# First feed-forward's guest: the product of values and keys written to an SBUF buffer and scanned from there

## The edit

`outer` writes its result to a new SBUF buffer `kv` with two slots instead of back into the PSUM bank, and frees the bank itself. `scan` reads the slot in SBUF and no longer frees the bank; it counts `scanned`, for which `weigh`, the `outer` two units later and the `scan` of the same column in the second half wait.

```diff
+        self.kv = s.sb("g_kv", [P, 2, HALF])
...
-        self.z_copied, self.opened, self.outered = (s.count(n) for n in ("g_z_copied", "g_opened", "g_outered"))
+        self.z_copied, self.opened, self.scanned = (s.count(n) for n in ("g_z_copied", "g_opened", "g_scanned"))
...
     def weigh(self, pool, w):
         h, m = divmod(w, HD)
-        self.wait_freed(pool, "unit", w)
+        pool.wait_ge(self.scanned.sem, self.scanned.at(w))
...
     def outer(self, dve, w):
         h, m = divmod(w, HD)
-        kv = self.bank("unit", w)[:, :]
         if m == 0:
             self.wait_freed(dve, "input", 4 * h)
         self.wait_filled(dve, "unit", w)
-        dve.scalar_tensor_tensor(kv, kv, self.t.bsv_large[:, m:m + 1], self.k_sb[:, HALVES[h]], ALU.add,
-                                 ALU.mult).then_inc(self.outered.sem, 1)
+        if w >= 2:
+            dve.wait_ge(self.scanned.sem, self.scanned.at(w - 2))
+        self.free(dve.scalar_tensor_tensor(self.kv[:, w % 2, :], self.bank("unit", w)[:, :],
+                                           self.t.bsv_large[:, m:m + 1], self.k_sb[:, HALVES[h]], ALU.add, ALU.mult),
+                  "unit", w)
 
     def scan(self, dve, w):
         h, m = divmod(w, HD)
         if m == 0:
             dve.wait_ge(self.opened.sem, self.opened.at(h))
-        dve.wait_ge(self.outered.sem, self.outered.at(w))
+        self.wait_freed(dve, "unit", w)
         if h:
-            self.wait_freed(dve, "unit", w - HD)
+            dve.wait_ge(self.scanned.sem, self.scanned.at(w - HD))
             dve.wait_ge(self.weighed.sem, self.weighed.at(w - HD))
-        self.free(dve.tensor_tensor_scan(self.mem[:, m, :], self.g_sb[:, HALVES[h]], self.bank("unit", w)[:, :],
-                                         self.mem[:, m, HALF - 1:HALF] if h else 0.0, ALU.mult, ALU.add), "unit", w)
+        dve.tensor_tensor_scan(self.mem[:, m, :], self.g_sb[:, HALVES[h]], self.kv[:, w % 2, :],
+                               self.mem[:, m, HALF - 1:HALF] if h else 0.0, ALU.mult,
+                               ALU.add).then_inc(self.scanned.sem, 1)
```

## What the kernel has to compute

```python
def step(M, inp):
    g_t, k_t, v_t, q_t = inp
    M = g_t[..., None, None] * M + k_t[..., None] * v_t[..., None, :]
    h = jnp.einsum('bhd,bhde->bhe', q_t, M)
    return (M, h)
```

## The kernel as it stood

| | |
|---|---|
| median of 3 runs | 1221.02 us (1220.72 to 1222.3) |
| profiled execution, its own time | 1215.49 us |
| span in the profile | 1213.6 us |
| busy: TensorE / ScalarE / VectorE / GpSimd | 1048.9 / 935.1 / 799.2 / 370.0 us |
| units of the guest in the first network | 16, from 431.3 to about 489 us |

### Its profile

The page is one execution under the profiler, slowest core; times in us unless marked ns, Lnnn a source line. Parts: engine busy times, 40 slices in busy tenths (PEclk is TensorE's granted clock), DMA queues, the critical chain, the costliest instruction groups (busy, mean ns, idle before and its releaser), DMA issues.

```text
span 1213.6 us, 15841 instructions
## 1 busy us (share of the span) xinstructions
PE 1048.9 (86%) x5850; PEld 370.4 (31%) x5850; DVE 799.2 (66%) x1184; ACT 935.1 (77%) x888; POOL 370.0 (30%) x254
## 2 busy tenths in 40 slices
PE   6767787777687999869998999889998899899997
PEld 3223333333233444412231222222222222234443
DVE  6789999999567589734654756446654543265665
ACT  7776565657166775759889998898988999987886
POOL 5129986768222055220330023100340000001110
PEclk9969999999799999979998999999998999999999
DMA  3001110111011001010101111010110111101111
GB/s 121 0 18 53 52 35 35 35 35 36 2 34 35 18 19 35 1 36 9 24 22 27 27 27 26 10 32 18 23 28 12 42 26 27 47 7 35 44 61 35
DMA packets 24206, 36.71 MB, mean 30 GB/s; under 512 B 7362, under 2 KB 11970, under 8 KB 24130
## 3 DMA queue, kind: packets, MB, share of 16 engines
q1 hardware_dynamic: 24130, 35.71, 10.8%
HBM read 16.82 MB, written 6.29 MB: 19 GB/s over the span
## 4 chain that ended last, share of the span: by engine, by line
PE 38%; ACT 9%; issue 5%; DVE 2%; SPq 1%; POOL 1%; DMA 1%; ACTq 0%; DVEq 0%; POOLq 0%
PE score_o_ps L1677 13%; ACT att_prob L1881 8%; PE score_s_ps L1662 7%; PE ffn_h_ps L159 5%; PE ffn_o_ps L159 5%; PE att_b_ps L1711 4%; PE att_b_ps L1764 1%; SPq L2168 1%; PE att_b_ps L1750 1%; PE score_o_ps L1689 1%; DMA att_k_st<-hv_part 1%; PE att_b_ps L1773 0%; DVE att_den L1929 0%; PE att_b_ps L814 0%; ACT L1881 0%
## 5 line engine op out<-in xcount | busy, mean ns | idle before, releaser
L1881 ACT ACTIVATE att_prob<-score_s_ps 128x1536 f32<-128x1536 f32 (+1 forms) x410 | 477.8, 1240 | 56.2 <-PE score_s_ps L1662 53.5
L1677 PE MATMUL score_o_ps<-att_prob,att_va 128*32 128x512 f32 x2048 | 278.6, 617 | 0.0
L1662 PE MATMUL score_s_ps<-att_q_st,att_k_st 32*128 32x512 f16 x1024 | 156.8, 393 | 43.8 <-ACT att_prob L1881 31.3
L770 POOL TENSOR_TENSOR scan_hc<-scan_state,scan_c_rep 128x1024 f32<-128x1024 f32 x64 | 152.4, 2402 | 67.9 <-DVE scan_state L714 67.7
L714 DVE TENSOR_TENSOR_SCAN scan_state<-scan_decay,scan_drive_ps 128x1024 f32<-128x1024 f32 x64 | 142.8, 2269 | 0.0
L149 PE MATMUL scan_y_ps<-scan_hc,all_ident 128*128 128x512 f32 x256 | 127.3, 622 | 11.4 <-DVE scan_y_sb L733 6.5
L690 ACT ACTIVATE scan_c_rep<-scan_c_ps 128x1024 f32<-128x1024 f32 x64 | 65.4, 1022 | 81.4 <-PE scan_c_ps L149 81.3
L1009 DVE SCALAR_TENSOR_TENSOR ffn_hid_lo<-ffn_hid,ffn_share,ffn_hid_hi 128x1024 f16<-128x1024 f32 x64 | 83.7, 1309 | 59.6 <-ACT ffn_hid_hi L992 59.4
L1624 POOL TENSOR_TENSOR guest_qm<-guest_mem,guest_q_sb 128x512 f32<-128x512 f32 x48 | 61.3, 1280 | 189.6 <-DVE guest_mem L1996 170.8
L1662 PEld LDWEIGHTS score_s_ps<-att_q_st,att_k_st 32*128 32x128 f16 x1024 | 37.3, 91 | 256.3 <-ACT att_prob L1881 185.5
L988 ACT ACTIVATE ffn_hid<-ffn_h_ps,ffn_be 128x1024 f32<-128x1024 f32 x64 | 71.2, 1113 | 34.8 <-PE ffn_h_ps L159 33.7
(11 more groups left out here) (276 smaller groups left out, 1571.4 us busy)
## 6 DMA issues: line engine op xcount, KB each, us to landing
ffn_w_sel<-w_split SPq DMA_DIRECT2D x16, 512.0 KB, 3.2
w_split<-scan_w_parts SPq DMA_DIRECT2D x8, 512.0 KB, 2.9
att_q_st<-hv_part SPq DMA_DIRECT2D x64, 64.0 KB, 2.1
att_k_st<-hv_part SPq DMA_DIRECT2D x64, 64.0 KB, 2.1
pre_x_half<-in_x SPq DMA_DIRECT2D x8, 256.0 KB, 4.9
scan_w_raw<-in_w1e SPq DMA_DIRECT2D x8, 256.0 KB, 3.3
scan_w_raw<-in_w2e SPq DMA_DIRECT2D x8, 256.0 KB, 3.5
out<-ffn_tok SPq DMA_DIRECT2D x8, 256.0 KB, 2.3
```

The costliest lines, as they stand in the source:

```text
L770: pool.tensor_tensor(hc[:, n % 4, :], state[:, k % 3, :], c_rep[:, n % 4, :], ALU.mult).then_inc(weighed.sem, 1)
L1662: last = pe.matmul(s_ps[e % 2][:, k, :], k_st[rows, g % 2, kc * P:(kc + 1) * P], q_st[rows, g % 2, HALVES[half]], start=True, stop=True)
L1677: last = pe.matmul(o_ps[half][32 * j:32 * j + 32, :], va[:, g % 2, kc, j, :], prob[:, (GH * v + j) % RING, :], start=kc == 0, stop=kc == K ...
L1881: act.activation(prob[:, first % RING:first % RING + k, :], s_ps[e % 2][:, 0:k, :], ACT.Exp).then_inc(exped.sem, 1)
```

## A guess before measuring

VectorE and TensorE were both taken as nearly full where the change acts. The terms, -1.5 + 0.06 + 0.5, summed to about -0.9 us, giving 1220.1 us, with a range of 1218.6 to 1222.0.

## Measured

About level: a run takes 0.38% more time than it did.

The changed kernel took 1223.39 us (median of 12 runs, 1219.99 to 1225.74) against 1220.17 us of the kernel before, run beside it: 1.0038 of it in the comparison of all runs, with a 95% interval of 1.0023 to 1.0053. That is slower by about 4.6 us (2.8 to 6.5), where 0.9 us of gain was forecast; the two medians themselves are 3.2 us apart, which lies inside that interval. A single run of either kernel moves by several microseconds, and the two profiled executions differ by 6.2 us before the changed code is reached: they came to the first multiply of the guest at 431.3 and 437.5 us. So the stages are compared by their own length here, from their own starts.

A forecast was written before the change was run, and what follows sets the result against it.

The forecast's parts named there:

- The term for the scans that meet GpSimd: Guest's scans on VectorE, now reading from SBUF: three or four meet GpSimd at +0.16 us each, 0.5 us lost in all.
- The opposite case: Eight second-half scans meet GpSimd at about +0.5 us: 4 us against 1.5 gained, about 1223.6 us; over 0.2% slower had 0.07.
- the gain from the earlier release: Bank freed 1.28 us earlier, at the multiply's end: TensorE's 2.1 us of waits can go, about 1.5 us gained.
- nothing changes outside the guest's units: Outside the guest nothing changes; the gain should pass through the later stages, which follow in program order.

## Looking back

### Why the prediction was wrong

The prediction was 1220.1 us, a gain of 0.9 us, from three terms: 1.5 us gained by the earlier release of the bank, 0.06 us lost because a scan from SBUF is a little slower, and 0.5 us lost where scans meet GpSimd. The kernel got slower, 1.0038 of before (1.0023 to 1.0053).

**The main cause.** After the change both inputs of the scan, the gates and the products, lie in SBUF. While GpSimd's multiply or addition, which reads SBUF too, is running, such a scan is held up. 11 of the 16 scans were lengthened, six in the first half and five in the second, and the 16 together went from 20.0 to 24.4 us. They run on VectorE, which is busy for 59.9 of the 60.6 us from the guest's first multiply to the end of its last scan. Two places of the profile show it best. Each has an addition to the residual on GpSimd, one multiply and one scan on VectorE; first the kernel before, then the kernel after (start us, duration us):

```profile
434.71 3.29 POOL L955 TENSOR_TENSOR all_x_t<-all_x_t,ffn_y 128x1024 f32<-128x1024 f32 x1
...
435.71 0.75 DVE L1249 SCALAR_TENSOR_TENSOR ffn_bank<-ffn_bank,all_bsv_large,ffn_g_k 128x512 f32<-128x512 f32 x1
436.49 1.22 DVE L1260 TENSOR_TENSOR_SCAN ffn_g_mem<-ffn_g_g,ffn_bank 128x512 f32<-128x512 f32 x1
```

```profile
440.92 3.29 POOL L955 TENSOR_TENSOR all_x_t<-all_x_t,ffn_y 128x1024 f32<-128x1024 f32 x1
441.92 0.74 DVE L1251 SCALAR_TENSOR_TENSOR ffn_g_kv<-ffn_bank,all_bsv_large,ffn_g_k 128x512 f32<-128x512 f32 x1
442.69 2.60 DVE L1263 TENSOR_TENSOR_SCAN ffn_g_mem<-ffn_g_g,ffn_g_kv 128x512 f32<-128x512 f32 x1
```

Before, the scan from the bank runs in full under GpSimd's addition and takes 1.22 us. After, the addition ends at 444.21 us and the scan at 445.29, so 1.08 us of its 2.60 lie behind GpSimd: nearly a whole scan. The multiply, with one input in the bank, is not held up in either kernel. The Trainium skill states this rule (SBUF — State Buffer, "Who interferes with whom"): a VectorE instruction with two SBUF inputs contends with a GpSimd instruction that reads SBUF, one with at most one SBUF input and outside the two-port modes does not, and the order of issue decides which of the two is blocked. The trace agrees: 2.60 us with both inputs in SBUF, 1.22 us with one of them in the bank.

Three kernels bear this out. With the bank's release put back to the end of the scan, and the scan still from SBUF, the kernel was as slow, 1.0029 of before (1.0015 to 1.0044), so the earlier release is not the cause. With GpSimd's multiply cut to 8 of its 512 columns the median scans were back at 1224 and 1284 ns, and the change then cost 0.3 us in the guest's 16 units instead of 2.9. With the multiply cut to half its columns it ended 0.1 us before the next scan, and the ordinary scans were back at 1225 ns, though GpSimd still worked in every unit.

**The term for the scans that meet GpSimd was the step that failed.** I took three or four scans at +0.16 us, 0.5 us in all. It was 11 at 0.4 us on average, 4.4 us. The 0.16 us came from the longest scan of the later guest, where few scans are lengthened (its median, 1284 ns, is within 1 ns of its shortest); that is another stage with another rhythm. Here the rhythm could be read before the change: GpSimd's multiply starts when a scan has ended, is itself held up by VectorE's low part, and ends 2.2 us after its start, while the next scan starts 1.8 us after that same point. So in an ordinary unit they overlap by 0.4 us.

**The opposite case came near in its mechanism, and in its number by luck.** I named as the strongest way to a slower kernel that scans of the second half meet GpSimd and stretch, and put it at 1223.6 us; the measured median is 1223.39. That is a scan held up by GpSimd, as it was. But the 1223.6 came from eight scans of the second half at +0.5 us, which is 4 us; what happened was six of the first half, 2.8 us together, and five of the second, 1.5 us; and the 1223.6 was counted from 1221.0 us, where the kernel before now measured 1220.2. I gave this case too little weight, because I counted operations that had been slow, not overlaps in time that were there.

**The size of the gain from the earlier release came out, its reason hardly.** I forecast 1.5 us, out of 2.1 us for which TensorE's matmuls waited for a bank and which the earlier release was to cover. (Its weight loads waited too, once for 1.6 us, which is longer than the 1.28 us by which the release moved.) With the release put back to the end of the scan, and the scan still from SBUF, the guest's 16 units took 62.0 us against 60.6 with the change: 1.4 us. But VectorE's idle time differed by only 0.2 us; the larger part was that two more low parts met GpSimd, at about 1 us each. And no gain is left in the whole time, 1223.24 us against 1223.39. TensorE's matmuls waited 0.7 us instead of 2.1 for a unit's bank. Between the kernels before and after VectorE regained the 0.65 us that it had waited for ScalarE within the units.

**That nothing changes outside the guest's units was not quite right.** The last scan now holds up a square on GpSimd (1.97 us instead of 1.03), VectorE waits 0.87 us for it instead of 0.18, and the attention comes 0.7 us later behind the last scan. From the first score activation of the attention to the end it is 684.1 us before and 684.6 us after, and 683.2 to 684.9 us over all profiles, so no change can be told there.

**The account.** The guest's 16 units take 2.9 us longer (60.6 against 57.7 us), with TensorE's granted clock at 1.00 in both, and the place behind them 0.7 us. The rest of the profile adds 0.5 us, which is within its spread: 4.1 us from the first multiply to the end, inside the measured 2.8 to 6.5 us. With GpSimd's multiply on 8 columns in both kernels that stretch to the end is 781.8 us with and without the change. The whole times do not bear out this last comparison: there the medians are 4.2 us apart with the narrow multiply too, at mean granted clocks of 0.958 and 0.962. Put on the same clock by the slope within each kernel's runs, which is an estimate, the change costs 0.8 us with the narrow multiply and 3.1 us with the full one. So shown are the lengthened scans and what they cost in the profiles; not settled is why the mean clock differs between kernels whose code ahead of the guest is the same, and what part of a whole time goes with it.

### What to carry to other kernels

Before moving an input of a VectorE operation from PSUM to SBUF, count its SBUF inputs: where it goes from one to two, look in the timeline for every GpSimd operation that runs when it starts, and charge it what is left of that one. In a steady loop this repeats in each unit, so one overlap read from one unit is to be multiplied by the count. A bank freed earlier was worth 1.4 us in the guest's units here and nothing that the whole time shows, and one more SBUF input cost 4.4 us of scans.

### What the runs showed of the hardware

Each of the 11 scans that were held up ended 1.07 to 1.09 us after the GpSimd operation that it met, whether that one had 0.4, 0.8 or 1.5 us left when the scan's record began. So the delay is what is left of GpSimd's operation, less 0.14 us for the scans of the first half (1.225 us long alone) and less 0.2 us for those of the second (1.284 us). For example, 0.43 us of overlap cost 0.29, and 1.52 us (442.69 to 444.21) cost 1.37.

It goes both ways. Where VectorE's low part, which reads only SBUF, came first, GpSimd's multiply took 2.2 us instead of 1.27; a GpSimd multiply of only 8 columns took 1.16 us in such a place and 0.20 us without it. A scan does the same once both its inputs are in SBUF: the addition to the residual that started 0.16 us after a scan from the bank took 2.34 us (479.83 us in the kernel before), and the one that started 0.17 us after a scan from SBUF took 3.26 us (487.80 us in the kernel after).
